# A four-layer graph network: edges of a tile sorted by node, run maxima in place of masked maxima, and key and value projections moved beside the neighbour sum

## The diff under test

A new stage `order_tiles` replaces the unpacking after each bucketing: it ranks the 128 edges of every tile by node, moves them into that order, and stores per edge a flag for the first and last edge of a node's run. In the graph-attention and attention stages, logits of 8 tiles are then turned at once, one scan on VectorE takes the running maximum within each run, the result is turned back, kept at the run's last edge and put on its node with the one-hot. The four one-hot and look-up buffers become eight and the loops go by pairs of groups. The keys and values of all edges are projected in the neighbour sum stage, chunk by chunk of 512 in the order of the input, and stored as rows of 264 numbers (`kv_rows`); layer 3 gathers one such row per edge and no longer projects. The plan of a stage is loaded with one contiguous piece per partition. Cut to its core:

```diff
+                def turn(i, h):
+                    pe.wait_ge(s_copied, i * 2 + (h + 1))
+                    pe.wait_ge(s_less_v, i * 2 + (h + 1))
+                    pe.wait_ge(s_less_a, i * 2 + (h + 1))
+                    for t in range(T):
+                        mm = pe.transpose(key_ps[:, h, t // 4, (t % 4) * P:(t % 4 + 1) * P],
+                                          key_r[:, h, t:t + 1].to_broadcast([P, P]), const["ident"][:, :])
+                    mm.then_inc(s_turned, 1)
+
+                def move(i, h):
+                    pe.wait_ge(s_moves, i * 2 + (h + 3))
+                    pe.wait_ge(s_tidy, i * 2 + (h + 1))
+                    for t in range(T):
+                        mm = pe.matmul(tidy_ps[:, h, t * F:(t + 1) * F], moves[:, h, t // 2, :, t % 2],
+                                       raw[:, bass.ds(i * 4 + (2 * h + t // 4), 1), :, t % 4].rearrange("p g f -> p (g f)"),
+                                       start=True, stop=True)
+                    mm.then_inc(s_moved, 1)
...
+                def compare(i, h):
+                    act.wait_ge(s_turned, i * 2 + (h + 1))
+                    act.wait_ge(s_rank, i * 4 + (2 * h + 2))
+                    for t in range(BYV, T):
+                        mm = nc.scalar.activation(junk_a[:, h, t, :], key_ps[:, h, t // 4, (t % 4) * P:(t % 4 + 1) * P], ACT.Sign,
+                                                  scale=-1.0, bias=key_r[:, h, t:t + 1], accum_out=less[:, h, t:t + 1])
+                    mm.then_inc(s_less_a, 1)
...
+                def rank_tiles(i, h):
+                    dve.wait_ge(s_turned, i * 2 + (h + 1))
+                    for t in range(BYV):
+                        mm = nc.vector.tensor_scalar(junk_v[:, h, t, :], key_ps[:, h, t // 4, (t % 4) * P:(t % 4 + 1) * P],
+                                                     key_r[:, h, t:t + 1], 0.0, ALU.is_lt, ALU.add, accum_out=less[:, h, t:t + 1])
+                    mm.then_inc(s_less_v, 1)
+                    dve.wait_ge(s_less_v, i * 2 + (h + 3))
+                    dve.wait_ge(s_moves, i * 2 + (h + 1))
+                    nc.vector.tensor_copy(rank[:, h, 0:BYV], less[:, h, 0:BYV]).then_inc(s_rank, 1)
+                    dve.wait_ge(s_less_a, i * 2 + (h + 3))
+                    nc.vector.tensor_scalar(rank[:, h, BYV:T], less[:, h, BYV:T], 0.5, (P - 1) / 2.0, ALU.mult, ALU.add
+                                            ).then_inc(s_rank, 1)
+
+                def make_moves(i, h):
+                    dve.wait_ge(s_rank, i * 4 + (2 * h + 6))
+                    dve.wait_ge(s_tidy, i * 2 + (h + 1))
+                    wide = [P, T // 2, P, 2]
+                    nc.vector.tensor_tensor(moves[:, h, :, :, :], lanes_2[:, :, :].unsqueeze(1).to_broadcast(wide),
+                                            rank[:, h, :].rearrange("p (c k) -> p c k", k=2).unsqueeze(2).to_broadcast(wide),
+                                            ALU.is_equal).then_inc(s_moves, 1)
...
+                def own_logits(b, k, r):
+
+                    for n in range(2):
+                        act.wait_ge(s_rows[r + n], (k - r) * (16 * G // RU) + 16 * G)
+                    nc.scalar.copy(ones_es[:, r // 2 % 2, :, :], rows[:, r:r + 2, :, ROW - 1:TABW].rearrange("p a j m -> p (a j) m")
+                                   ).then_inc(s_own, 1)
...
-                def spread(k, r, free=True):
-
-                    pe.wait_ge(s_rows[r], (k - r) * (16 * G // RU) + 16 * G)
-                    for h in range(H):
-                        if free:
-                            pe.wait_ge(s_max, k * H + (h + 1 - H))
-                        for j in range(G):
-                            mm = pe.transpose(es_ps[:, h, j * P:(j + 1) * P],
-                                              rows[:, r, j, ROW + h:ROW + h + 1].to_broadcast([P, P]), const["ident"][:, :])
-                        mm.then_inc(s_es, 1)
+                def turn_logits(b, r):
+
+                    pe.wait_ge(s_own, b + 1)
+                    pe.wait_ge(s_ends, b + 1)
+                    pe.wait_ge(s_best, b + 1)
+                    pe.matmul(turn_ps[:, r // 2 % 2, 0:P], ones_es[:, r // 2 % 2, :, :].rearrange("p t m -> p (t m)"),
+                              const["ident"][:, :], start=True, stop=True)
+                    pe.matmul(turn_ps[:, r // 2 % 2, P:2 * P], ends[:, r // 2, 0, :, :].rearrange("p t m -> p (t m)"),
+                              const["ident"][:, :], start=True, stop=True).then_inc(s_turn, 1)
+
+                def turn_back(b, r):
+                    pe.wait_ge(s_best, b + 3)
+                    pe.wait_ge(s_final, b + 1)
+                    pe.matmul(back_ps[:, 0:T * M], best[:, r // 2 % 2, :], const["ident"][0:T * M, 0:T * M], start=True, stop=True
+                              ).then_inc(s_back, 1)
+
+                def to_nodes(b, k, r):
+                    pe.wait_ge(s_final, b + 2)
+                    pe.wait_ge(s_gmax, b + 1)
+                    pe.wait_ge(s_hot, k + 2)
+                    for t in range(T):
+                        mm = pe.matmul(node_ps[:, t * M:(t + 1) * M], hot[:, r + t // G, t % G, :], final[:, r // 2 % 2, t, :],
+                                       start=True, stop=True)
+                    mm.then_inc(s_node, 1)
...
-                def maximum(k, r, h):
-                    if h == 0:
-                        dve.wait_ge(s_far, k + 1)
-                    dve.wait_ge(s_es, k * H + (h + 1))
-                    dve.sem_inc(s_dpast, 1)
-                    nc.vector.tensor_tensor_reduce(junk[:, h, :], es_ps[:, h, :], far[:, r % U, :], 1.0, -2 * FAR,
-                                                   ALU.add, ALU.max, gmax[:, h:h + 1]).then_inc(s_max, 1)
-
...
+                def running_maximum(b, r):
+                    dve.wait_ge(s_turned, b + 1)
+                    dve.wait_ge(s_final, b + 1)
+                    nc.vector.tensor_tensor_scan(best[:, r // 2 % 2, :], turn_ps[:, r // 2 % 2, P:2 * P],
+                                                 turned[:, r // 2 % 2, :], -2 * FAR, ALU.add, ALU.max).then_inc(s_best, 1)
+
+                def final_values(b, r):
+                    dve.wait_ge(s_back, b + 1)
+                    nc.vector.tensor_tensor(final[:, r // 2 % 2, :, :], back_ps[:, 0:T * M].rearrange("p (t m) -> p t m", m=M),
+                                            ends[:, r // 2, 1, :, :], ALU.mult).then_inc(s_final, 1)
+
+                def group_maximum(b, r):
+                    at_pass(tp, b, 2)
+                    dve.wait_ge(s_node, b + 1)
+                    node = node_ps[:, 0:T * M].rearrange("p (t m) -> p t m", m=M)
+                    tp.did(nc.vector.tensor_scalar(absent[:, :], node[:, :, 0], -1.0, FAR, ALU.add, ALU.mult))
+                    tp.wait()
+                    tp.did(nc.vector.tensor_tensor(top[:, :, :], node[:, :, 1:M], absent[:, :].unsqueeze(2).to_broadcast([P, T, H]),
+                                                   ALU.add))
+                    tp.wait()
+                    nc.vector.tensor_reduce(gmax[:, r // 2 % 2, :, :], top[:, :, :].rearrange("p (a j) h -> p a h j", a=2), AX.X,
+                                            ALU.max).then_inc(s_gmax, 1)
...
+                def load(c, r, tail):
+                    if not (isinstance(c, int) and c < 2):
+                        sp.wait_ge(s_turn, c * 2 - 2)
+                    for t, a in ((0, keys), (1, values)):
+                        sp.dma_start(raw[:, r % 2, t, :, :], a[chunk_rows(c, tail), :].rearrange("(p j) d -> p j d", j=G)
+                                     ).then_inc(s_raw[r % 2], 16)
+
+                def store(c, r, tail):
+                    sp.wait_ge(s_taken, c * 2 + 2)
+                    if tail:
+
+                        for n in range(2):
+                            sp.wait_ge(s_both[n], 16 * ((c + 1 - n) // 2))
+                    sp.dma_start(kv[chunk_rows(c, tail), :].rearrange("(p j) d -> p j d", j=G), both[:, r % 2, :, :]
+                                 ).then_inc(s_both[r % 2], 16)
+
...
+                def turn(c, r):
+                    for t in range(2):
+                        if t == 0:
+                            pe.wait_ge(s_raw[r % 2], (c - r) * (32 // 2) + (r // 2 + 1) * 32)
+                        if not (isinstance(c, int) and c == 0):
+                            pe.wait_ge(s_turned, c * 2 + (t - 1))
+                        for j in range(G):
+                            mm = pe.transpose(turn_ps[:, t, j * P:(j + 1) * P], raw[:, r % 2, t, j, :], const["ident"][:, :])
+                        mm.then_inc(s_turn, 1)
+
+                def project(c, r):
+                    for t, w in ((0, wk), (1, wv)):
+                        pe.wait_ge(s_turned, c * 2 + (t + 1))
+                        if not (isinstance(c, int) and c == 0):
+                            pe.wait_ge(s_taken, c * 2 + (t - 1))
+                        for j in range(G):
```

(149 more changed lines are left out.)

830 lines of the change are left out of this document (496 added, 334 removed).

## The computation

```python
def gat_conv(x, W, a_src, a_dst, b, src, dst):          # layers 0 (twice) and 2, 4 heads
    h = (x @ W).reshape(n, H, C)
    e = leaky_relu(sum(h * a_src, -1)[src] + sum(h * a_dst, -1)[dst], 0.2)
    m = segment_max(e, dst)
    ex = exp(e - m[dst])
    return segment_sum(h[src] * (ex / segment_sum(ex, dst)[dst])[:, :, None], dst) + b

h = relu(layernorm(x)); x = x + 0.5 * gat_conv(h, ..., src, dst) + 0.5 * gat_conv(h, ..., dst, src)
h = relu(layernorm(x))                                  # layer 1: complement sum
c = sum(h, 0) - segment_sum(h[src], dst)
x = x + (c / norm(c)) @ W.T + b
h = relu(layernorm(x)); x = x + gat_conv(h, ..., src, dst)
h = relu(layernorm(x))                                  # layer 3: attention, 8 heads, keyed by src
q = (h @ Wq.T + bq); k = edge_attr_1 @ Wk.T + bk; v = edge_attr_2 @ Wv.T + bv
score = einsum('ehd,ehd->eh', q[src], k) / 4
ex = exp(score - segment_max(score, src)[src])
x = x + (segment_sum(v * ex / segment_sum(ex, src)[src], src)) @ Wo.T + bo
```

## The kernel as it stood

| measure | value |
|---|---|
| median of 3 runs | 20743.57 us (20735.52 to 20745.73) |
| profiled execution: time, span | 20737.12 us, 20735.4 us |
| granted TensorE clock, mean | 0.796 of full speed |
| VectorE busy | 14251.3 us (69%) |
| TensorE busy | 13309.1 us (64%) |
| GpSimd busy | 12646.1 us (61%) |
| ScalarE busy | 6833.5 us (33%) |

### Its profile

One profiled execution on the slowest core, in us unless ns is written; L12 is line 12 of the kernel. 1 busy time (PEld: TensorE's weight loads), 2 busy tenths in 40 slices (PEclk: granted clock), 3 DMA queues, 4 the chain that ended last, 5 costly groups with the idle time before them and its releaser, 6 DMA issues. The chain is left out here.

```text
span 20735.4 us, 370774 instructions
## 1 busy us (share of the span) xinstructions
PE 13309.1 (64%) x97628; PEld 12654.6 (61%) x97628; DVE 14251.3 (69%) x43839; ACT 6833.5 (33%) x18828; POOL 12646.1 (61%) x11989
## 2 busy tenths in 40 slices
PE   0102237777767777634444677776788888888887
PEld 0101127777757777633333577775788888888887
DVE  8869848888758888711111588886677777777775
ACT  0000115555535555400000355554233333333332
POOL 3855846666646666477775466664555555555553
PEclk8555669989878999855555799997888888888887
DMA  0000022212332112421113222123211111111114
GB/s 6 1 19 1 2 44 49 48 48 48 46 44 48 48 48 48 43 53 51 51 51 34 46 48 48 48 48 30 45 40 41 41 40 40 41 41 40 41 40 33
DMA packets 498614, 822.79 MB, mean 40 GB/s; under 512 B 281806, under 2 KB 316964, under 8 KB 497188
## 3 DMA queue, kind: packets, MB, share of 16 engines
q0 software_dynamic: 382976, 756.79, 17.8%
q1 hardware_dynamic: 114724, 58.22, 2.1%
HBM read 782.78 MB, written 31.46 MB: 39 GB/s over the span
## 5 line engine op out<-in xcount | busy, mean ns | idle before, releaser
L1686 DVE CUSTOM_DVE_ANT_0 e_junk<-e_spread_ps,e_far 128x512 bf16<-128x512 f32 x3712 | 2520.1, 689 | 1173.2 <-PE e_spread_ps L1608 1041.3
L1484 POOL DMA_INDIRECT e_krow<-in_edge_attr,e_idx x1856 | 1804.7, 972 | 2103.7 <-PE e_row_ps L1573 1346.9
L615 POOL DMA_INDIRECT e_rows<-table,e_idx x1856 | 1843.7, 993 | 1229.3 <-issue 552.8
L1608 PE MATMUL e_spread_ps<-ident,e_score 128*128 128x128 f32 x14848 | 2506.7, 303 | 42.6 <-DVE e_gmax L1686 41.9
L615 POOL DMA_INDIRECT e0f_rows<-table,e0f_idx x1856 | 1811.7, 976 | 1173.8 <-issue 557.3
L615 POOL DMA_INDIRECT e0b_rows<-table,e0b_idx x1856 | 1841.9, 992 | 1108.7 <-issue 550.1
L1161 POOL DMA_INDIRECT e_rows<-h_rows,e_idx x1856 | 1812.2, 976 | 753.6 <-issue 487.4
L1484 POOL DMA_INDIRECT e_vrow<-in_edge_attr_n,e_idx x1856 | 1752.6, 944 | 565.6 <-issue 504.7
L1608 PEld LDWEIGHTS e_spread_ps<-ident,e_score 128*128 128x128 f32 x14848 | 2020.5, 158 | 73.0 <-DVE e_gmax L1686 72.2
L1186 PE MATMUL e_sum_ps<-e_rows,e_hot 128*128 128x128 f32 x3712 | 958.2, 440 | 1512.0 <-DMA e_rows<-h_rows,e_idx 1501.1
L1186 PEld LDWEIGHTS e_sum_ps<-e_rows,e_hot 128*128 128x128 f32 x3712 | 826.5, 328 | 1643.6 <-issue 1523.6
(11 more groups left out here) (488 smaller groups left out, 36636.6 us busy)
## 6 DMA issues: line engine op xcount, KB each, us to landing
e0f_rows<-table,e0f_idx POOLq DMA_INDIRECT x1856
e0b_rows<-table,e0b_idx POOLq DMA_INDIRECT x1856
e_rows<-h_rows,e_idx POOLq DMA_INDIRECT x1856
e_rows<-table,e_idx POOLq DMA_INDIRECT x1856
e_krow<-in_edge_attr,e_idx POOLq DMA_INDIRECT x1856
e_vrow<-in_edge_attr_n,e_idx POOLq DMA_INDIRECT x1856
target_quads<-t_send,t_to POOLq DMA_INDIRECT x416
source_quads<-s_send,s_to POOLq DMA_INDIRECT x416
```

Of the source, the lines that this page charges most:

```text
L615: nc.gpsimd.indirect_dma_start(rows[:, r, j, :], None, table[:, :], bass.IndirectOffsetOnAxis(ap=idx[:, r, j:j + 1], axis=0)).then_inc(s_r ...
L1484: nc.gpsimd.indirect_dma_start(ring[:, r % 2, j, :], None, t[:, :], bass.IndirectOffsetOnAxis(ap=idx[:, r, j:j + 1], axis=0)).then_inc(s[r ...
L1608: mm = pe.transpose(spread_ps[:, h % 2, j * P:(j + 1) * P], score[:, r % 2, j, h:h + 1].to_broadcast([P, P]), const["ident"][:, :])
L1686: nc.vector.tensor_tensor_reduce(junk[:, h % 2, :], spread_ps[:, h % 2, :], far[:, r % 2, :], 1.0, -2 * FAR, ALU.add, ALU.max, gmax[:, h:h ...
```

## A guess before measuring

Bounds: VectorE in graph-attention, GpSimd's gathers in the neighbour sum, TensorE in the last layer. Terms -3750 - 900 + 1530 + 400 - 200 = -2920 us gave 17820 us, range 17100 to 18600.

## On the chip

Change in run time: +10.5%.

The changed kernel takes 22934.32 us (median of 3 runs, 22908.53 to 22940.33) against 20743.57 us before: the ratio is 1.1055, with a 95% interval of 1.1033 to 1.1077. The predicted range, 17100 to 18600 us, is missed by far, and on the other side. The profiled execution of the changed kernel spans 22938.6 us.

What follows compares the result with a forecast made beforehand.

Steps and rivals of the forecast that it cites:

- The graph-attention stages run at the gathers' pace: Three graph-attention stages: from about 6.05 to 5.4 us a group, just above the gathers' 5.17; 900 us less together.
- TensorE falls to the clock of 0.50: Way to a slower kernel, 21570 us, chance 0.03: graph-attention gains nothing, neighbour sum +1540, sorting +2320, last layer -2830 us.
- Layer 3 saves 3750 us: Last layer: without masked maxima, projections and four of eight gathers, 14.1 us a group becomes 6.0; 3750 us less.
- Sorting costs 1530 us: New sorting of edges: 2 x 232 passes of 8 tiles at some 3.3 us each, 1530 us more.
- The projections beside the neighbour sum cost 400 us: Neighbour sum: 16 TensorE operations and 1 MB of transfers added to 403 groups, about 6.2 us each; 400 us more.
- Contiguous plan loads save 200 us: Loads of the stages' plans: made contiguous, they save about 200 us.

## Review

### Why the prediction was wrong

The main cause of the slower kernel is TensorE's granted clock in the three graph-attention stages. With the masked maxima, TensorE did 16 spread transposes of 128 columns a group there and was granted 0.91 of full speed; with run maxima it was 83% busy, about half of that with products of 5 and 8 columns, and was granted 0.52. At that level its work takes about 7.0 us a group, above the 5.17 us of the gathers, and each stage of 464 groups grew from about 2720 us to 3780 to 3920 us, 3323 us in all. Two runs show it. With the masked maxima, and the buffers and loop that go with them, put back in these stages alone, the kernel took 19645.69 us, so that the run maxima there cost 3288 us. With the run maxima kept and 24 unread transposes a pair of groups added in TensorE's waits, the clock rose to 0.89, layer 0 backward fell from 3780.5 to 2815.8 us, and the kernel took 20347.11 us, 2587 us less than without them. Nothing in the kernel uses the added work, and the clock is what changed with it: at the full level a pair took 11.03 us, about 3.0 us of it the added transposes, so the stage's own work and waits took about 4.0 us a group, below the 5.17 us of the gathers. Work added behind each group's sum of messages tells the same: 16 wide transposes a group raised the clock to 0.81 and cost the stage 81 us, while 8 products of 5 columns, 16 passes, left it at 0.50 and cost 1605 us. Why the one kind of work raised the clock and the other did not, whether by its columns or because transposes are another operation, is not shown.

Point by point, as the prediction put it:

- *The graph-attention stages run at the gathers' pace, 5.4 us a group, 300 us less in each.* Wrong, and this step turned the sign: 8.15 us a group in layer 0 backward (3780.5 / 464). (The 6.05 us a group that the saving was counted from was 5.87 by the gathers, 2725.5 / 464, so even 5.4 us would have saved about 220 us a stage.) VectorE did get free, 1089.58 us busy in 3000, but what replaced its maxima was called about 1 us a group for the engines together. On TensorE alone the node products took 3.41 us and the two turns and the turn back 1.9 us a pair, so 2.7 us a group at the lower level. The spreads were counted as relief for TensorE, and without them the clock fell from 0.91 to 0.52.
- *TensorE falls to the clock of 0.50 that the neighbour sum showed; then the graph-attention stages gain nothing.* The prediction had the mechanism, as its way to a slower kernel, but at a chance of 3% and with the wrong size: 0 us instead of +3323 us. It also put the clock's cost on the neighbour sum, at 9 us a group, where the clock was 0.96 in the 1000 us looked at and a group took 5.38 us. Its 8 us a group for layer 3 was near the 7.50 us measured.
- *Layer 3 saves 3750 us, from 14.1 to 6.0 us a group.* The direction was right, the size was not: 2490 us. The 14.1 us came from a window that also held the end of layer 2, whose last gather starts at 14324.5 us, and the node products; from first to last gather (14578.1 to 20546.1 us) the kernel before took 5968.0 / 464 = 12.86 us. After the change it took 7.50 us, at a clock of 0.75; with unread transposes in its waits the clock was 0.92 and the stage took 6.57 us a group. So about 0.9 us of the 1.50 us above the forecast is the clock; what the rest is stays open.
- *Sorting costs 1530 us.* Right in kind: all up to the first gather grew by 1356 us. The sorting took 687 us for the target order and 684 us for the source order (first to last of its transposes), about 2.95 us for each pass of 8 tiles, where 3.3 us were forecast.
- *The projections beside the neighbour sum cost 400 us.* It was 98 us: 2498.3 us for 2400.5. In the 1000 us with a clock of 0.96 TensorE was busy in 731.70 us, and in the whole stage the gathers waited only 33.0 us for TensorE's sums, so they still set the pace.
- *Contiguous plan loads save 200 us.* Nearly so: before, five plan loads took 45.5 us each from issue to landing; after, four took 11.3 to 11.5 us and one 7.2 us, about 175 us less. One of them lies ahead of the first gather. All between the stages and at the end shrank by only 84 us, so something else there grew.

In every 40 us from 10000 to 10400 us of the changed kernel the granted clock was 0.50 to 0.54. With the 16 wide transposes a group behind the sums it was 1.00 in the first of these stretches and 0.66 to 0.89 in the others. The Trainium skill, "Trainium Architecture — The Big Picture", section "What this means for kernel authors", says that TensorE runs at 1.2 or 2.4 GHz depending on its recent activity; the two levels, 0.50 and 1.00 here, and the rise with added transposes agree with it. Not measured are fewer unread transposes behind the sums than 16 a group, and a version in which the run maxima need fewer or wider products.

### What to carry to other kernels

Before wide matmuls are taken away from TensorE, ask at which clock the rest will run: price what is left at the lower level as well, from a stage of the same profile that shows it, and see whether it then exceeds the next limit (here 7.0 us a group at the lower level against 5.17 us of gathers). Do not price products of a few columns by their columns (here 346 ns for 5 columns and 447 ns for 132). And take a stage's time per group from its first to its last gather, not from a window that holds other work.

### What the runs showed that was not expected

Work that nobody reads made the kernel 11% faster (20347.11 for 22934.32 us) when 24 transposes a pair of groups stood in TensorE's waits, and 2% slower (23429.63 us) when 32 stood behind the sums, though the clock rose in both. TensorE was 83% busy and still granted 0.52 of its clock; with 16 wide transposes a group behind the sums it was just as busy, 83%, and was granted 0.81. With narrow products added it was 89% busy and had 0.50; with transposes in the waits 96% and 0.89. At the lower level the 16 node passes took 3.41 us, at the full one 1.84 us. In the neighbour sum, 1 MB of transfers for each 512 edges beside the gathers (247 GB/s in the window for 51 before) cost 98 us.
